# The copied maximum of two attentions placed between the scores of the two pairs of heads

### Which function is being tuned?

```python
q = jnp.einsum('bsc,hcd->bhsd', xn, wq)
k = jnp.einsum('btc,hcd->bhtd', yn, wk)
v = jnp.einsum('btc,hcd->bhtd', yn, wv)
a = jax.nn.softmax(jnp.einsum('bhsd,bhtd->bhst', q, k) * D ** (-0.5), axis=-1)
if causal:
    s, t = (a.shape[-2], a.shape[-1])
    mask = (jnp.arange(t)[None, :] > jnp.arange(s)[:, None]).astype(a.dtype)
    a = a * mask
o = jnp.einsum('bhst,bhtd->bhsd', a, v)
```

### What was edited?

The plain maximum now stands ahead of the first pair's scores, whatever the model says of banks. The kept maximum stands on TensorE between the first pair's and the second pair's scores. ScalarE's copy of it stands in ScalarE's order ahead of the first pair's exponential (a step of its own, `copy_kept`, listed before the scores), and VectorE's reduction of the copy comes after the plain one, as before. Operations and their sizes stay as they are.

```diff
-    def keep(self, step):
+    def keep(self, step, pair):
...
         self.occupy(self.ROUNDED, groups)
         bank = self.a.bank_of[step] = self.bank()
-        self.scalar = max(self.scalar, self.now + self.ROUNDED + self.SEEN) + self.KEEP
-        self.banks[bank] = self.scalar + self.HELD - self.TAKE
-        self.held = step[1], self.scalar
-        self.a.keep_next(step[1])
+        until = max(self.copies_from, self.now + self.ROUNDED + self.SEEN) + self.KEEP
+        late = max(0.0, until - (self.weighed[pair] - 1.02))
+        self.weighed[pair] += late
+        self.scalar += late
+        self.banks[bank] = until + self.HELD - self.TAKE
+        self.held = step[1], until
         yield "keep", step[1]
...
     def pair_kept(self, n):
 
         if self.fits(n, "rows"):
-            yield from self.keep(self.chosen((2, 3)))
-        if self.fits(n, "rows") and self.free() <= self.could("rows", [3]) + self.slack:
             yield from self.place(self.chosen((2, 3)))
-            yield from self.held_taken()
-
-    def between_scores(self, n):
-        if self.held:
-            if self.fits(n, "rows"):
-                yield from self.place(self.chosen((2, 3)))
+        if self.fits(n, "rows"):
+            self.next_kept, self.copies_from = self.chosen((2, 3)), self.scalar
+            self.a.keep_next(self.next_kept[1])
+            yield "copy_kept", self.next_kept[1]
+
+    def between_scores(self, n, c):
+        if self.next_kept:
+            step, self.next_kept = self.next_kept, None
+            yield from self.keep(step, (self.a.number(n, c), 0))
             yield from self.held_taken()
...
-                yield from pace.between_scores(n)
+                yield from pace.between_scores(n, c)
...
-            elif step == "keep":
+            elif step == "copy_kept":
                 kept, before = self.kept_at(i)
                 w.wait_ge(*self.maxed.at(*i))
```

More of the change, by code:

```diff
@@ L1045, in __init__ @@
         self.ahead = 3 if self.folded else 2
-        self.held = None
+        self.held = self.next_kept = None
     def begin(self, mode, groups=range(4), after=0.0):
```

### What does the profiler show before the change?

The page is one execution under the profiler, slowest core; times in us unless marked ns, Lnnn a source line. Parts: engine busy times, 40 slices in busy tenths (PEclk is TensorE's granted clock), DMA queues, the critical chain, the costliest instruction groups (busy, mean ns, idle before and its releaser), DMA issues.

```text
span 1456.7 us, 24758 instructions
## 1 busy us (share of the span) xinstructions
PE 1400.6 (96%) x9902; PEld 800.2 (55%) x9902; DVE 852.2 (59%) x1764; ACT 761.9 (52%) x1161; POOL 576.4 (40%) x629
## 2 busy tenths in 40 slices
PE   8999999999999999999999999999999999999997
PEld 5577863333333257886653443653344443768996
DVE  3288647668999646126763785336788882323321
ACT  4644325666666656323254777442688886333330
POOL 3043225233323431721021575501688887506111
PEclk9999999999999999999999999998999999999999
DMA  7000000000110028762300001403000000662100
GB/s 230 1 1 1 1 12 1 8 9 16 52 32 28 3 95 293 279 223 60 31 22 0 1 2 59 131 1 137 1 2 2 2 2 30 233 223 92 53 10 9
DMA packets 75209, 86.95 MB, mean 60 GB/s; under 512 B 27161, under 2 KB 60917, under 8 KB 73942
## 3 DMA queue, kind: packets, MB, share of 16 engines
q1 hardware_dynamic: 72182, 79.10, 17.1%
q0 software_dynamic: 2912, 6.26, 1.2%
HBM read 64.25 MB, written 21.37 MB: 59 GB/s over the span
## 4 chain that ended last, share of the span: by engine, by line
PE 81%; DVE 9%; POOL 3%; ACT 3%; issue 2%; DMA 1%; SPq 0%; POOLq 0%; DVEq 0%; ACTq 0%
PE psum L1711 12%; PE psum L1730 10%; PE psum L1675 6%; PE psum L4122 5%; PE psum L3383 4%; PE psum L736 4%; PE psum L3374 4%; PE psum L1927 3%; PE psum L1753 3%; PE psum L4133 3%; DVE a_nm L1840 2%; PE psum L3352 2%; PE psum L724 2%; PE psum L751 2%; PE psum L1961 2%
## 5 line engine op out<-in xcount | busy, mean ns | idle before, releaser
L1840 DVE TENSOR_REDUCE a_nm<-psum 128x1 f32<-128x512 f32 x302 | 198.1, 681 | 82.9 <-PE psum L1675 78.9
L1840 DVE TENSOR_REDUCE xa_nm<-psum 128x1 f32<-128x512 f32 x256 | 161.7, 682 | 49.7 <-PE psum L1675 44.2
L1765 ACT ACTIVATE xn<-psum 128x1024 f32<-128x1024 f32 (+1 forms) x96 | 86.2, 949 | 51.1 <-PE psum L1711 51.1
L1765 ACT ACTIVATE a_w<-psum 128x1024 f32<-128x1024 f32 x86 | 83.4, 1021 | 19.0 <-PE psum L1711 18.5
L1765 ACT ACTIVATE xa_w<-psum 128x1024 f32<-128x1024 f32 (+2 forms) x96 | 79.7, 885 | 19.6 <-PE psum L1711 19.4
L1711 PE MATMUL psum<-a2qT,a2kT 32*128 32x512 f32 x512 | 84.3, 587 | 0.0
L1675 PE MATMUL psum<-a2kr,a2qr 32*128 32x512 bf16 x256 | 70.1, 393 | 6.8 <-DVE a_nm L1840 5.9
L1675 PE MATMUL psum<-xa_ckr,xa_cqr 32*128 32x512 bf16 x256 | 65.7, 382 | 1.7 <-POOL xa_ckr L1974 1.0
L1675 PEld LDWEIGHTS psum<-a2kr,a2qr 32*128 32x128 bf16 x256 | 20.7, 91 | 77.4 <-DVE a_nm L1840 48.4
L1772 ACT ACTIVATE a_kept<-psum 128x512 f32<-128x512 f32 x82 | 49.3, 601 | 25.0 <-PE psum L1675 23.9
L1707 PE MATMUL psum<-a_mrow,onesb 2*128 2x512 bf16 x384 | 60.7, 383 | 0.6 <-ACT a2w L1765 0.3
(11 more groups left out here) (590 smaller groups left out, 3464.3 us busy)
## 6 DMA issues: line engine op xcount, KB each, us to landing
mo_w<-in_L_ffn_W SPq DMA_DIRECT2D x14, 1024.0 KB, 7.8
sw_wv<-in_L_ffn_w_v SPq DMA_DIRECT2D x4, 2048.0 KB, 19.3
scratch_a2v<-co_stages SPq DMA_DIRECT2D x16, 256.0 KB, 3.1
scratch_a2k<-co_stages SPq DMA_DIRECT2D x16, 256.0 KB, 5.7
a2kT<-scratch_a2k SPq DMA_DIRECT2D x8, 512.0 KB, 8.0
a2v<-scratch_a2v SPq DMA_DIRECT2D x4, 1024.0 KB, 12.2
sw_wp<-in_L_ffn_w_proj SPq DMA_DIRECT2D x4, 1024.0 KB, 19.9
scratch_yd<-zero SPq DMA_DIRECT2D x8, 256.0 KB, 2.2
```

The costliest lines, as they stand in the source:

```text
L1765: e.activation(self.weights(n, c)[:, 2 * jj:2 * jj + 2, lo:S], ps[:, pr:pr + 2, lo:S], ACT.Exp, scale=self.scale).then_inc(*self.weighed.m ...
L1840: e.tensor_reduce(self.nm[n % 3][:, q, part, h:h + 1], view, AX.X, ALU.max, negate=True).then_inc(*self.max_taken.mark(*i))
```

### How long did it take before?

| what | before |
|---|---|
| median of 3 runs | 1458.71 us (1456.67 to 1464.81) |
| the profiled execution | 1458.66 us, span 1456.7 us |
| busy share of the span | PE 96%, DVE 59%, ACT 52%, POOL 40% |
| 1095 to 1160 us, in the second attention | PE busy 65.00 of 65.00 us, DVE 56.50, ACT 53.06, POOL 57.21 |
| copies of maxima by ScalarE (L1772) | 82 in the trace, 597 ns each in the median, from 797.9 to 1202.5 us |
| exponentials of the second attention (L1765) | 1021 ns each |
| reductions of maxima by VectorE (L1840, L1846) | 681 and 675 ns each |

### What was predicted before the run?

TensorE, almost never idle, was taken to be paced also by waits for maxima banks VectorE or ScalarE still read. 6.3 us gained less 4.1 us lost, about 2 us net, gave 1456.5 us, range 1447 to 1468 us.

### What happened to the run time?

Run time went up by 3.4%.

The changed kernel took 1515.8 us (median) against 1466.1 us for the kernel before on the same chips: the ratio is 1.0342, 95% interval 1.0311 to 1.0373, which is clearly slower. The profiled execution has a span of 1512.4 us against 1456.7 us, 55.7 us more.

A forecast was written before the change was run, and what follows sets the result against it.

The forecast's parts named there:

- Where the second bank is late, the first pair no longer waits for it, a gain of 6.3 us: On TensorE, first-pair scores stop waiting for VectorE's late bank: 0.1 to 0.2 us in about half the steps, 42 x 0.15.
- Work behind the first pair's matmuls starts 0.25 us later: On TensorE, work put behind the first pair's matmuls starts 0.25 us after them; ScalarE's copy then moves by about 0.25 us.
- The slack of 0.38 us ahead of the exponential: On ScalarE, the copy has 0.38 us to spare; moved, it still ends before the exponential wants to start, using most up.
- The second maximum behind the scores waits for the later copy, a loss of about 0.1 us in half of the steps: Where the second bank is early, the second maximum and the values wait for the later copy: 41 x 0.1 = 4.1 us lost.
- The strongest way to the other side costs 0.15 us in 83 steps, 1471 us: Later copy delays values every step and pushes exponentials into the next step's scores: 12 us; slower by over 0.5% given 0.27.
- the pushed exponentials: Part of the 12 us slower case: the later copy pushes exponentials into the next step's scores; no separate size given.

### Why was the prediction wrong?

It forecast 1456.5 us and no real change, starting from 1458.7 us, the median of three runs; measured were 1515.8 us against 1466.1 us (medians of ten), slower by 3.4%.

The main cause: a matmul that stands behind others in TensorE's program is not seen as complete before they are, even where it works on other rows of the array and is recorded as started early. With the kept maximum (the one that ScalarE copies) behind the first pair's four long matmuls, ScalarE's copy began 1.34 us into the step instead of 0.42 us, its bank came free at 1.99 instead of 1.07 us, the second maximum behind the scores waited for that bank, and the values stood behind that maximum: they began 2.31 us into the step instead of 1.53 us. Eight steps of the second attention took 30.79 us instead of 25.45 us, 0.67 us more for each. What shows the cause is a pair of runs. With the kept maximum moved ahead of the four long matmuls, but left behind the two short ones, and nothing else changed, its matmul started at the same distance of about 0.17 us behind the first pair's first one, the copy followed 0.42 us after it instead of 1.17 us, and the kernel took 1461.91 us (ratio to before 0.9992, interval 0.9963 to 1.002). Moved ahead of all scores it took 1459.76 us (0.9972, interval 0.9944 to 0.9999).

Point by point:

- "Where the second bank is late, the first pair no longer waits for it, a gain of 6.3 us": not seen. Between 1080 and 1210 us TensorE's waits for VectorE fell from 22.0 to 13.6 us, but only together with the longer steps. With the kept maximum put ahead of the four long matmuls, where the copy is early, they were 21.7 us, and the kernel took as long as before (ratio 0.9992).
- "Work behind the first pair's matmuls starts 0.25 us later": about right, 0.16 us later. **The step that failed is the next one**, that the copy therefore moves by 0.25 us as well. It took the start of the matmul for its completion. The copy moved by 0.92 us. The slack of 0.38 us ahead of the exponential was not used up but overrun, and the exponential began 1.83 us into the step instead of 1.40 us.
- "The second maximum behind the scores waits for the later copy, a loss of about 0.1 us in half of the steps": the path was right, the size and the count were not. It is 0.67 us a step in the steady part of the second attention, and 81 of the 82 copies made a weight load wait (45 before). 14.0 us came in the first attention (27 copies) and 40.3 us in the second (55 copies), of 55.7 us in all.
- "The strongest way to the other side costs 0.15 us in 83 steps, 1471 us": named the right path, values held back by the later copy in every step, at a fifth of its size (12 of 55.7 us). That the pushed exponentials would add to it was hardly borne out: TensorE's weight loads of scores and values waited 37.6 us for exponentials instead of 36.5 us.

Two other explanations fell. The program counts all of TensorE's marks on one semaphore, so that a wait for the maximum includes the scores' mark ahead of it. With the maxima counted on a semaphore of their own the copy still began 1.34 us into the step, and the kernel took 1511.34 us (ratio to before 1.0354, interval 1.0292 to 1.0417): the order is TensorE's own. And the late exponential is not what costs: besides the 1.1 us above, with the copy put behind the exponential, so that the exponential does not wait for it, the kernel rose to 1622.56 us (one run), and the waits of TensorE's weight loads for the copy went from 74.4 to 155.0 us.

The Trainium skill, page "TensorE: Matmul & The Clock Gate", section "The mechanism", states that matmuls are "pc-monotone in start AND end", with no reordering. For the end, the traces agree: 1.17 us from the start of the kept maximum to its copy with the four long matmuls ahead of it, 0.42 us with only the two short ones ahead. By that rule the copy could not begin before the first pair's scores were complete, and the exponential's start before the change, 1.40 us into the step, already told when that is. For the start these records differ from the page, and the records decide here: the kept maximum is recorded from 1122.33 us, the four long matmuls ahead of it in the program from 1122.39 us on.

What stays open: whether the kept maximum's own work is done early and only reported late, or is itself late, since no run reads its result without waiting for its mark; how much of the 6.0 us by which the first three steps of the second attention were longer (three steady steps give 2.0 us) belongs to the granted clock of 0.50 there; and why the copy behind the exponential cost 1.30 us a step and not 1.0 us, with a mean granted clock of 0.956 instead of 0.983.

### What carries over to other kernels?

Small matmuls on different rows of the array are recorded side by side, but in these runs the consumer of one could not begin before the matmuls ahead of it in the program were complete: 1.17 us from its start with four long ones ahead, 0.42 us with two short ones. So a short matmul whose consumer is in a hurry belongs ahead of the long ones, and one put "in the shadow" of long ones makes its consumer wait for them. In a forecast, take the time at which a consumer may start from the end of the last matmul *ahead of or at* the one it reads, then follow the buffer it frees to whatever stands behind in TensorE's order. Here a copy that came 0.92 us later made each step 0.67 us longer.

### What did the runs show of the hardware that was not expected?

- The record of an overlapped matmul does not show when its result can be used. In the changed kernel the kept maximum is recorded from 1122.33 us for 0.38 us, and its consumer, ScalarE's copy, began at 1123.50 us, after 0.60 us in which ScalarE stood idle (1.30 us in the next step). What the profile names as the releaser depends on the semaphore: with one counter for all it named the scores (L1714), with a counter for the maxima it named the maximum (L1679), at the same 1.34 us into the step.
- In the changed kernel the kept maximum (1122.33 us) is recorded as started ahead of the first pair's long matmuls (1122.39 us), which stand ahead of it in the program. By these records the starts were not in program order across rows; the times at which the consumers began fit completion in that order.
- At the start of the second attention the granted clock differed between the kernels: 1.00 from 1030 us before, 0.50 (1.2 GHz) from 1045 to 1055 us after. Both had been at 0.50 in the stage ahead (before from 1010 to 1020 us, after from 1020 to 1040 us). In the kernel before it had come back to 1.00 by 1025 us and stayed there; in the changed one it came back for a part of 1040 to 1045 us (0.84 on average, TensorE busy for 3.90 of the 5 us) and fell again. What this difference costs was not measured by itself.
